# Closing turns of self-attention interleaved with cross-attention maxima, and a third PSUM bank for those maxima

### Which function is being tuned?

```python
x = x + _L0_attn_ref(_layernorm(x, axis=-1), ...)                  # compressed, fine and window branches
x = x + _L0_xattn_ref(_layernorm(x, axis=-1), ctx_2048, ctx_2048)
x = x + _L0_ffn_ref(_layernorm(x, axis=-1), ...)                   # 64 experts, top 8, and a shared one

def _L0_xattn_ref(q, k, v):                                        # q, k, v: 16 x 128 x 256
    h = 8
    qh = q.reshape(b * h, d // h, m)
    kh = k.reshape(b * h, d // h, -1)
    vh = v.reshape(b * h, c // h, -1)
    qk = jnp.einsum('bdm,bdn->bmn', qh, kh) * scale
    sm = jax.nn.softmax(qk, axis=-1)
    return jnp.einsum('bmn,bcn->bcm', sm, vh).reshape(b, c, m)
```

### What does the change do?

PE's closing turn is written out on its own: the last values, then the turns and the projection of sequence 15 set among the eight maxima tiles of sequence 1. The maxima tiles rotate over three banks (bank 6 joins), with one semaphore for the reads. DVE reduces one tile of sequence 1, not two, before the fine branch of sequence 15, then four, the residual, and the last three. The ones for `keys_x[2]` and `keys_x[3]` are set by POOL. The waits for `pv_kept` and `attn_added` move from ahead of the first cross score to the first use of the banks they guard.

```diff
--- before.py
+++ after.py
@@ -737,7 +737,7 @@
                 last.then_inc(S("out_done"), 1)
 
             pe.wait_ge(S("ld_attn"), LD_ATTN)
-            for b in BATCHES:
+            for b in range(-1, B):
                 n, q, l = b + 1 < B, 0 <= b < B, b >= 1
                 if l:
                     values(b - 1, 5)
@@ -750,11 +750,6 @@
                         query_transposes(pe, b + 1)
                     if u == 2 and n:
                         block_scores(b + 1)
-                    if b == B and u == 0:
-                        cross_shift_transposes(pe, 0)
-                    if b == B and u in (0, 2, 5, 9):
-                        for m in {0: (0, 1), 2: (2, 3), 5: (4, 5), 9: (6, 7)}[u]:
-                            cross_max_scores(pe, 1, m)
                     if u == 3:
                         if q:
                             values(b, 0)
@@ -798,6 +793,18 @@
                             pv_transposes(b, WINDOW)
                         if n:
                             row_transposes(b + 1)
+            values(B - 1, 5)
+            cross_shift_transposes(pe, 0)
+            cross_max_scores(pe, 1, 0)
+            pv_transposes(B - 1, FINE)
+            cross_max_scores(pe, 1, 1)
+            cross_max_scores(pe, 1, 2)
+            out_transposes(B - 1)
+            cross_max_scores(pe, 1, 3)
+            cross_max_scores(pe, 1, 4)
+            out_project(B - 1)
+            for m in range(5, XH):
+                cross_max_scores(pe, 1, m)
 
 
         def attn_scalar(act):
@@ -1035,17 +1042,16 @@
                 if b == -1:
                     comp_values_vector(dve)
                 if b == B:
-                    for m in range(2):
-                        cross_reduce_max(dve, 1, m)
+                    cross_reduce_max(dve, 1, 0)
                 if l:
                     add_branch(b - 1, FINE)
-                if 13 <= b < B:
+                if 13 <= b < B - 1:
                     cross_ones(dve, b - 13)
                 if b == B - 1:
                     for m in range(4):
                         cross_reduce_max(dve, 0, m)
                 if b == B:
-                    for m in range(2, 6):
+                    for m in range(1, 5):
                         cross_reduce_max(dve, 1, m)
                 if n:
                     for m in range(4):
@@ -1071,11 +1077,8 @@
                         cross_reduce_max(dve, 0, m)
                 if q:
                     add_branch(b, WINDOW)
-                if b == B - 1:
-                    dve.wait_ge(S("cout_done"), B)
-                    cross_ones(dve, 3)
                 if b == B:
-                    for m in range(6, 8):
+                    for m in range(5, 8):
                         cross_reduce_max(dve, 1, m)
 
 
@@ -1226,6 +1229,8 @@
                     cross_query_low(pool, 2)
                 if 11 <= b < B - 1:
                     cross_zero_queries(pool, b - 11)
+                if b == B - 1:
+                    cross_ones_late(pool)
 
 
 
@@ -1251,7 +1256,7 @@
         xq, xq_hi, xq_lo, ctx_v = [xn[:, 0, :], xn[:, 1, :]], ctx_hi, ctx_lo, ctx_in
         XROWS = 64 + 3 * XC
         XSCORE = [bank[0], bank[1]]
-        XMAX = [bank[2], bank[3]]
+        XMAX = [bank[2], bank[3], bank[6]]
         XPV, XT, XOUT = bank[4], bank[5], bank[7]
         MAX_ORDER = (0, 2, 1, 3)
 
@@ -1312,9 +1317,11 @@
                         sp.wait_ge(S(f"ld_heads{p}"), 128 * (b // 2))
                     if b >= 4:
                         sp.wait_ge(S("xscore_done"), XH * (b - 3))
-                    if b < 4:
+                    if b < 2:
                         sp.wait_ge(S("keys_zeroed"), b + 1)
                         sp.wait_ge(S("query_zeroed"), b + 1)
+                    elif b < 4:
+                        sp.wait_ge(S("query_zeroed"), b + 3)
                     load_keys(b, p, s)
                     sp.wait_ge(S(f"xq_out{p}"), 32 * (b // 2 + 1))
                     load_queries(b, p, s)
@@ -1326,13 +1333,15 @@
             if b == 0 and m == 0:
                 for n in range(2):
                     pe.wait_ge(S(f"smax_read{n}"), 4 * B)
+                pe.wait_ge(S("rows_f_kept"), B)
             if m == 0:
                 pe.wait_ge(S(f"ld_heads{b % 2}"), 128 * (b // 2 + 1))
-            if 4 * b + m // 2:
-                pe.wait_ge(S(f"xmax_read{m % 2}"), 4 * b + m // 2)
+            g = XH * b + m
+            if g >= 3:
+                pe.wait_ge(S("xmax_read"), g - 2)
             for n in range(2):
                 k = 2 * (pair % 2) + n
-                last = nc.tensor.matmul(XMAX[m % 2][:, n * D:n * D + D],
+                last = nc.tensor.matmul(XMAX[g % 3][:, n * D:n * D + D],
                                         query_x[s][0:XROWS, k, pair // 2, c * 128:c * 128 + 128],
                                         keys_x[s][0:XROWS, k, :], start=True, stop=True)
             last.then_inc(S("xmax_scored"), 1)
@@ -1343,14 +1352,13 @@
                 dve.wait_ge(S("xmaxT_done"), b - 1)
             hs = 2 * MAX_ORDER[m % 4]
             nc.vector.tensor_reduce(xmax[b % 2][:, m // 4, hs:hs + 2],
-                                    XMAX[m % 2][:].rearrange("p (h n) -> p h n", h=2),
-                                    AX, ALU.max).then_inc(S(f"xmax_read{m % 2}"), 1)
+                                    XMAX[(XH * b + m) % 3][:].rearrange("p (h n) -> p h n", h=2),
+                                    AX, ALU.max).then_inc(S("xmax_read"), 1)
 
         def cross_shift_transposes(pe, b):
             if b == 0:
                 pe.wait_ge(S("cout_kept"), B)
-            for n in range(2):
-                pe.wait_ge(S(f"xmax_read{n}"), 4 * b + 4)
+            pe.wait_ge(S("xmax_read"), XH * b + XH)
             if b >= 2:
                 pe.wait_ge(S("xvalue_ready"), b - 1)
             for c in range(2):
@@ -1393,6 +1401,12 @@
             pool.wait_ge(S("rawT_done"), (5, 9, 13, 16)[s])
             nc.gpsimd.memset(query_x[s][:].bitcast(F32), 0.0).then_inc(S("query_zeroed"), 1)
 
+        def cross_ones_late(pool):
+            pool.wait_ge(S("csim_done"), B)
+            nc.gpsimd.memset(keys_x[2][:].bitcast(F32), 1.0).then_inc(S("query_zeroed"), 1)
+            pool.wait_ge(S("cout_done"), B)
+            nc.gpsimd.memset(keys_x[3][:].bitcast(F32), 1.0).then_inc(S("query_zeroed"), 1)
+
         def cross_ones(dve, s):
             nc.vector.memset(keys_x[s][:].bitcast(F32), 1.0).then_inc(S("keys_zeroed"), 1)
 
@@ -1424,6 +1438,8 @@
                     pe.wait_ge(S("xprob_ready"), 8 * b + 8)
                     if b:
                         pe.wait_ge(S("xpv_kept"), b)
+                    else:
+                        pe.wait_ge(S("pv_kept"), 2 * B)
                 for c in range(2):
                     for j in range(4):
                         h = 2 * j + hh
@@ -1437,6 +1453,8 @@
                 pe.wait_ge(S("xpv_kept"), b + 1)
                 if b:
                     pe.wait_ge(S("xdone"), b)
+                else:
+                    pe.wait_ge(S("attn_added"), B)
                 for n in range(4):
                     last = nc.tensor.transpose(XOUT[:, n * 128:n * 128 + 128], xpv[:, n * 128:n * 128 + 128], ident[:])
                 last.then_inc(S("xturned"), 1)
@@ -1448,8 +1466,6 @@
                 last.then_inc(S("xturned"), 1)
 
             pe.wait_ge(S("prob_ready"), UNITS * B)
-            pe.wait_ge(S("pv_kept"), 2 * B)
-            pe.wait_ge(S("attn_added"), B)
             for i in range(B + 2):
                 for u in range(XH):
                     if i < B:
```

### What does the profiler show before the change?

The page is one execution under the profiler, slowest core; times in us unless marked ns, Lnnn a source line. Parts: engine busy times, 40 slices in busy tenths (PEclk is TensorE's granted clock), DMA queues, the critical chain, the costliest instruction groups (busy, mean ns, idle before and its releaser), DMA issues.

```text
span 1175.6 us, 22718 instructions
## 1 busy us (share of the span) xinstructions
PE 1092.7 (93%) x7480; PEld 894.8 (76%) x7480; DVE 615.7 (52%) x1405; ACT 550.6 (47%) x1174; POOL 618.8 (53%) x755
## 2 busy tenths in 40 slices
PE   5979999999999889999668999999999999999997
PEld 4757777677677666776457888888888888888886
DVE  7755677777876767886652333333334333333333
ACT  2426666666666536777343333333334333333332
POOL 4775656656587402210006666666666666666664
PEclk9969999999999988999759999999999999999999
DMA  5201111111101135663005343434345334444342
GB/s 131 64 1 28 29 32 38 33 38 30 40 24 46 42 68 122 159 155 65 14 30 142 95 124 98 120 101 118 104 115 145 111 110 109 114 105 114 105 119 65
DMA packets 75062, 96.98 MB, mean 82 GB/s; under 512 B 20508, under 2 KB 55964, under 8 KB 74988
## 3 DMA queue, kind: packets, MB, share of 16 engines
q1 hardware_dynamic: 74988, 96.05, 31.4%
HBM read 82.73 MB, written 13.12 MB: 82 GB/s over the span
## 4 chain that ended last, share of the span: by engine, by line
PE 58%; DVE 3%; ACT 1%; issue 1%; DMA 1%; POOL 1%; DVEq 0%; POOLq 0%; SPq 0%; ACTq 0%
PE bank L1713 29%; PE bank L1725 16%; PE bank L1407 3%; PE bank L1335 3%; PE bank L1430 3%; DVE xmax L1345 1%; PE bank L1441 1%; ACT probs L1477 0%; DMA comb<-combine_scratch 0%; PE bank L1706 0%; PE bank L1673 0%; POOL hidden L1962 0%; PE bank L1681 0%; PE bank L1447 0%; PE bank L1691 0%
## 5 line engine op out<-in xcount | busy, mean ns | idle before, releaser
L1962 POOL TENSOR_TENSOR hidden<-act_u,comb 128x512 f32<-128x512 f32 x132 | 216.5, 1640 | 250.5 <-DVE act_u L1930 135.1
L1930 DVE TENSOR_TENSOR act_u<-act_g,bank 128x512 f32<-128x512 f32 x128 | 88.1, 688 | 372.2 <-PE bank L1713 246.4
L1839 ACT ACTIVATE act_g<-bank 128x512 f32<-128x512 f32 x132 | 79.0, 598 | 334.9 <-PE bank L1713 334.9
L1713 PE MATMUL bank<-x_hi,up_hi 128*128 128x512 f32 x512 | 201.9, 394 | 3.3 <-POOL up_lo L1968 3.3
L1713 PE MATMUL bank<-x_lo,up_hi 128*128 128x512 f32 x512 | 201.2, 393 | 0.0
L1713 PE MATMUL bank<-x_hi,up_lo 128*128 128x512 f32 x512 | 199.7, 390 | 0.0
L861 ACT ACTIVATE probs<-bank 128x512 f32<-128x512 f32 x192 | 114.1, 604 | 87.0 <-PE bank L680 49.1
L1725 PE MATMUL bank<-down_hi,h_hi 128*128 128x256 f32 x528 | 150.0, 284 | 3.9 <-POOL down_lo L1972 3.9
L1725 PE MATMUL bank<-down_hi,h_lo 128*128 128x256 f32 x528 | 150.1, 284 | 0.0
L1725 PE MATMUL bank<-down_lo,h_hi 128*128 128x256 f32 x528 | 150.0, 284 | 0.0
L1713 PEld LDWEIGHTS bank<-x_hi,up_hi 128*128 128x128 f32 x512 | 97.1, 190 | 20.9 <-POOL up_lo L1968 4.0
(11 more groups left out here) (263 smaller groups left out, 2211.4 us busy)
## 6 DMA issues: line engine op xcount, KB each, us to landing
comb<-combine_scratch SPq DMA_DIRECT2D x132, 256.0 KB, 3.8
up_in<-in_w_up SPq DMA_DIRECT2D x66, 256.0 KB, 3.6
down_in<-in_w_down SPq DMA_DIRECT2D x66, 128.0 KB, 3.8
keys_x<-key_rows_x SPq DMA_DIRECT2D x32, 192.0 KB, 3.3
ctx_in<-in_ctx SPq DMA_DIRECT2D x32, 128.0 KB, 2.1
key_rows_x<-ctx_hi SPq DMA_DIRECT2D x256, 16.0 KB, 1.5
query_x<-xq_rows_hi SPq DMA_DIRECT2D x64, 64.0 KB, 3.2
key_rows_x<-ctx_lo SPq DMA_DIRECT2D x128, 16.0 KB, 1.5
```

What stands on the lines that cost most here:

```text
L1713: last = nc.tensor.matmul(out[:], wp[p][:, c, s, :], xp[:, c, t:t + 512], start=k == 0, stop=k == 5)
L1839: nc.scalar.activation(act_g[h][:], GATE[h][:], ACT.Silu).then_inc(S(f"gated{h}"), 1)
L1930: ins = nc.vector.tensor_tensor(act_u[h][:], act_g[h][:], UP[h][:], ALU.mult)
L1962: nc.gpsimd.tensor_tensor(hidden[h][:], act_u[h][:], comb[p][:, 512 * h:512 * h + 512], ALU.mult)\
```

### How long did it take before?

| what | value |
|---|---|
| time, median of 3 runs | 1173.27 us (1171.6 to 1175.24) |
| profiled execution, its own time | 1177.35 us |
| span of the profile | 1175.6 us |
| busy share of PE, DVE, ACT, POOL | 93%, 52%, 47%, 53% |
| row maxima (L1345), whole kernel | x128, 83.8 us, mean 684 ns |
| 409 to 437 us (turns 15 and 16 of self-attention) | PE busy 22.77 of 28 us, granted clock 0.88 |
| 437 to 453 us (cross turns 0 and 1) | PE busy 15.57 of 16 us, granted clock 0.78 |
| 464.02 to 471.78 us (one later cross turn) | PE busy 7.76 of 7.76 us, DVE 6.32, ACT 5.56, granted clock 1.00 |

### Did it help?

Run time went down by 1.1%.

The changed kernel takes 1160.91 us (median of 4 runs, 1159.73 to 1164.29) against 1174.26 us for the kernel before in the same comparison (4 runs, 1171.6 to 1177.17): a ratio of 0.9891 with a 95% interval of 0.9858 to 0.9923. It is faster, by about 13 us, or 1.1%.

What follows compares the result with a forecast made beforehand. PE's nearly serial stream, held by DVE in the closing turn, was taken to carry the hand-over's saving to the end. 5.4 - 1 + 1.5 + 2, about 8 us, gave 1165.3 us, with 1160.5 to 1169.5 us 8 times in 10.

Steps and rivals of the forecast that it cites:

- The closing turn: Closing turn of self-attention: the first cross score starts at about 431.5 us instead of 436.96, 5.4 us less.
- The chain of DVE's steps: Closing turn, from 426.36 us: one maximum 0.64, fine branch 1.42, four more maxima 2.56 us, ending at 430.98.
- One reason given for it: End of the closing turn: the first cross score, no longer behind the residual, starts at about 431.5 us.
- Three late maxima: After the residual: the three maxima left there, 1.9 us, hold up the next ones and may give back 1 us.
- the clock in cross turns 0 and 1: Cross turn 0, granted clock 0.78 from 437 to 453 us: less crawling at a low clock returns about 1.5 us.
- The later turns: Later cross turns: PE waited for a maxima tile's read once in each, 2.3 us in 11 turns; nearly all ends.
- the bank's gain: Cross turns: a third bank saves some 2 us over all turns, unless ACT's softmax becomes the next limit.
- The way to slower: Cross turns 0 to 2: PE idles on late maxima, clock at half, key loads late; about 1177 us, slower 0.02.

### Why was the prediction right, and where its sum was too small?

The time forecast was 1165.3 us, in a range of 1160.5 to 1169.5; 1160.91 us was measured, 0.4 us inside the range's lower end. The direction held, the gain was about 13 us instead of 8. The main cause of the measured gain is the third PSUM bank: PE no longer waits for DVE to read maxima tiles in the cross turns, and the clock stays up where it fell behind such a wait. Put alone into the kernel before, the bank took it from 1174.45 to 1166.9 us (a ratio of 0.9942, 0.9923 to 0.9962). With two banks put back the changed kernel took 1168.91 us (0.9959, 0.9946 to 0.9973), 8.0 us more, and its trace shows 8.05 us more from the last values of sequence 15 to the end of cross-attention (2.92 in the closing turn and cross turns 0 and 1, 5.13 from cross turn 2 on). The new order of the closing turn and the ones set by POOL make up the rest, in the closing turn; the times alone resolve neither of the two by itself.

- **The closing turn: right in size, with help from the clock.** Forecast were 5.4 us less from the last values of sequence 15 to the first cross score; it was 12.21 us and became 6.53, 5.68 less. The chain of DVE's steps by which it was summed is in the trace: one maximum (0.61 us between starts, 422.33 to 422.94), the fine branch (1.40 us, forecast 1.42), four maxima (2.48 us, forecast 2.56), and the score 0.39 us behind them. The sum had no term for PE's clock there, which was 1.00 after the change and 0.73 before. It mattered: with the ones set by DVE again DVE's four maxima ended at 426.96 us, but at the lower clock the score began only at 428.55, 1.59 us behind them.
- **Why it shrinks: all three parts, not the order alone.** Take the closing turn and cross turns 0 and 1 together: 29.27 us before, 22.11 after. With two banks put back it is 25.03, with the old order 24.80, with the ones set by DVE again 23.78. The three losses, 2.92, 2.69 and 1.67 us, add up to 7.28, about the whole 7.16. The kernel before with the bank alone has 26.60.
- **What stays open there: the clock.** Each of these figures is from one trace. With any one part taken back the clock fell in the closing turn (0.82, 0.73, 0.84), and with all three it stayed at 1.00. But in the changed kernel's trace it had fallen a turn earlier: turn 15 of self-attention took 18.70 us at 0.82, and 16.47 us at 1.00 with the old order of the closing turn put back, though both kernels run the same code in it. No trace shows the changed kernel's closing turn behind a turn 15 at 1.00. With turn 15 counted in, the stretch is 40.81 us in the changed kernel, 41.27 with the old order, 41.83 with two banks, 42.43 with the ones set by DVE and 46.06 before; counted so, the order is worth 0.5 us and not 2.7.
- **One reason given for it was wrong.** The prediction let the first score gain by no longer standing behind the residual. The residual of sequence 15 ended at 427.15 us, the score began at 427.21, right behind the last maxima tile: by this trace it would have come at almost the same moment with the wait kept. No run put that wait back alone.
- **Three late maxima and the clock in cross turns 0 and 1: both terms too small.** Forecast were 1 us lost to the three maxima that DVE reads after the residual and 1.5 won by the clock. PE's idle time in these turns rose by 1.54 us (0.43 to 1.97), in two waits of 0.74 and 1.04 us above all, and its busy time fell by 3.02 (16.63 to 13.61) as the granted clock went from 0.79 to 1.00. The net is 1.48 us, where the sum had 0.5. Not all of the loss is the late maxima's: ahead of the second wait DVE also set the tiles `xvalue` for about 1.1 us. The bank alone, in the old order, gave these turns the same length (15.59 us), so the earlier start was not needed for this gain.
- **The later turns: right.** Some 2 us were forecast from the waits of 0.2 us that each later cross turn had; from cross turn 3 on it was 1.72 (101.05 to 99.33), and no wait for a maximum is left there.
- **The step that failed: the bank's gain was summed over the short waits alone.** The prediction took the third bank's worth from the steady turns, from rows that begin at 460 us, and so left out cross turn 2, where DVE works through a chain of normalisation steps for 2.7 us ahead of its maxima. In the kernel before PE stood still there for 1.86 us, until 456.94 us, and behind the gap 16 value matmuls took 1.75 us instead of 1.07. A third tile spans the chain: waits of 0.5 us remain, the clock stays at 1.00 and the turn takes 7.99 us instead of 11.43. That is 3.44 us that the sum did not hold, most of what was missing. The bank put alone into the kernel before gives the turn 7.95 us, the two banks put back into the changed kernel 11.41 us.
- **The way to slower did not come.** It had PE idle on the late maxima, the clock at half through cross turns 0 to 2 and loads of keys that come too late. PE did idle, but the clock was 1.00 in these turns and no wait of PE for a load shows there.
- **The rest is not shown to be the change.** In the two traces the change saves 12.3 us from the closing turn to the end of cross-attention; the medians differ by 13.35, and the interval of the ratio spans 9 to 17 us. Turns 0 to 14 of self-attention, whose code is the same, took 320.6 us in the one trace before (clock 0.98) and 315.6 to 316.5 us in the five others (1.00).

### What carries over to other kernels?

Count the buffers between two engines by the longest stretch that the reader may be away, not by the steady turn: a spare PSUM bank saved 1.7 us over all the ordinary cross turns and 3.4 us in the one turn where its reader had a chain of small steps first. Read the waits from the first turns of a stage too: the view that gave the forecast began just behind the longest one. At a hand-over between two stages, list what the reader's engine does in order and look for what another engine can do; one memset of 0.91 us taken off DVE was worth 1.7 us by the traces, and another of about 1.1 us (`xvalue`) still stands ahead of a wait of PE. When summing what a wait costs PE, look at the clock in the rows behind it as well as at the gap.

### What did the runs show of the hardware that was not expected?

A gap of PE can cost nearly as much again in the clock. In cross turn 2 with two banks put back PE idled 1.86 us after two turns at a granted clock of 1.00, and the turn's mean clock was 0.85, as in the kernel before: the 16 value matmuls behind the gap took 1.94 us with two banks in the new order, 1.75 us in the kernel before, against 1.07 us at 1.00. The turn lost 3.4 us in all, 1.86 of it the gap. The Trainium skill, "TensorE: Matmul & The Clock Gate", section "Part 1: The HAM clock gate (the "warmup" mystery)", states that the lower clock, 1.2 of 2.4 GHz, is the default and that activity lifts it. The two levels agree with the traces: the projection's four matmuls took 1.09 us at 1.00 and 1.91 to 2.08 us where the clock had fallen. What lifted it no run here shows.

The length of the last gap does not by itself tell whether the clock falls. In the closing turn it stayed up behind a gap of 1.32 us in the changed kernel, and it fell within a microsecond behind one of 0.91 us with two banks put back. Nor is it the same in each execution: turn 15 of self-attention took 16.46 to 16.80 us at 1.00 in four of the six traces and 18.65 to 18.70 us at 0.82 in two, and nothing was changed in the turns ahead of it. These are its windows (start:end and length in us, busy us and instructions of PE, its weight loads, DVE, ACT and POOL, granted clock, DMA share, GB/s) in the changed kernel and in the same kernel with the old order of the closing turn; the code of turn 15 is the same in both, and in both PE has a gap of 1.24 us shortly before it:

```profile
401.98:420.68 18.70, 18.60 (x138) 14.36 (x137) 10.28 (x26) 10.20 (x19) 4.09 (x4) 0.82 0.22 41
403.26:419.73 16.47, 15.93 (x139) 12.03 (x138) 10.20 (x26) 10.08 (x19) 4.09 (x4) 1.00 0.17 47
```

What decides there stays open.
